# Rows of causal maxima issued by ACT on its own queue in place of SP

## The edit

The step `rows` leaves SP's list. ACT issues the same three DMAs itself, at the end of the step `mT`, after waiting for its own copy to be complete.

```diff
 STAGE1_SP = """
-    f_stack:0 f_stack:1 minus:0 a_stack:0 rows:0.0-1 a_stack:1 rows:0.2-3 rows:1.0-3 f_stack:2 f_stack:3
+    f_stack:0 f_stack:1 minus:0 a_stack:0 a_stack:1 f_stack:2 f_stack:3
 """
@@ SP
-            def max_rows(n, g):
-
-                sp.wait_ge(a_mT_done, NG * n + g + 1)
-                for i in range(PARTS):
-                    sp.dma_start(qs[n][MROW + i:MROW + i + 1, g * HG:(g + 1) * HG, :],
-                                 a_mrows[g % 2][i * HG:(i + 1) * HG, :]).then_inc(a_mrow[g], 16)
-
@@ ACT, a_turned_max(n, g)
                 act.activation(a_mrows[g % 2][:, :], ps_misc[:, :].bitcast(BF16)[0:PARTS * HG, 0:SEQ],
                                ACT.Copy).then_inc(a_mT_done, 1)
+                act.wait_ge(a_mT_done, gi + 1)
+                for i in range(PARTS):
+                    act.dma_start(qs[n][MROW + i:MROW + i + 1, g * HG:(g + 1) * HG, :],
+                                  a_mrows[g % 2][i * HG:(i + 1) * HG, :]).then_inc(a_mrow[g], 16)
```

More of the change, by code:

```diff
@@ L448, in _ @@
                     spill_and_stack("a", n, A_PASS[n])
-                if step == "rows":
-                    max_rows(n, i)
         @block.gpsimd
```

## What the kernel has to compute

```python
qkv = x @ in_proj_w.T + in_proj_b
scores = jnp.einsum('bqhd,bkhd->bhqk', q, k) * d ** (-0.5)
scores = jnp.where(_mask(s)[None, None], -jnp.inf, scores)     # causal
attn = jax.nn.softmax(scores, axis=-1)
ctx = jnp.einsum('bhqk,bkhd->bqhd', attn, v).reshape(b, s, e)
return ctx @ out_proj_w.T + out_proj_b
```

```python
x = x + 0.5 * _L0_ffn_ref(_layernorm(x), ...)     # f pass: attention without a mask, l2 norms, gelu
x = x + _L0_attn_ref(_layernorm(x), ...)          # a pass: causal attention
x = x + 0.5 * _L0_ffn_ref(_layernorm(x), ...)     # f pass
x = x + 0.5 * _L1_ffn_ref(_layernorm(x), ...)
x = x + _L1_attn_ref(_layernorm(x), ...)
x = x + 0.5 * _L1_ffn_ref(_layernorm(x), ...)
```

## The kernel as it stood

| | |
|---|---|
| median of 3 runs | 552.23 us (551.74 to 555.54) |
| profiled execution: its time, its span | 554.84 us, 552.9 us |
| spans of the 8 cores | 538.1 to 552.9 us |
| busy PE, DVE, ACT, POOL | 385.7, 418.2, 312.4, 175.6 us |
| DMA, all on one dynamic queue | 22.19 MB, 17.7% of 16 engines' span |

### Profiler output for the unedited kernel

The page is one execution under the profiler, slowest core; times in us unless marked ns, Lnnn a source line. Parts: engine busy times, 40 slices in busy tenths (PEclk is TensorE's granted clock), DMA queues, the critical chain, the costliest instruction groups (busy, mean ns, idle before and its releaser), DMA issues. The chain is left out here.

```text
span 552.9 us, 6893 instructions; the slowest of 8 cores (538.1 to 552.9 us)
## 1 busy us (share of the span) xinstructions
PE 385.7 (70%) x2063; PEld 164.7 (30%) x2063; DVE 418.2 (76%) x968; ACT 312.4 (57%) x781; POOL 175.6 (32%) x244
## 2 busy tenths in 40 slices
PE   0448798787979559978678787883565818487665
PEld 0222113121434234533222121222244403164344
DVE  6788999997887437671699768978788699835874
ACT  1129999997364235666689868992143623333233
POOL 6300711120123202434011101014445499814552
PEclk9859999897969879999899978996587755678589
DMA  4152055005301610003600460000200000000001
GB/s 112 56 132 59 0 136 101 1 30 136 64 2 59 139 34 3 3 1 106 126 0 2 117 113 0 2 1 0 57 2 0 0 0 1 1 0 2 0 1 38
DMA packets 16142, 22.61 MB, mean 41 GB/s; under 512 B 3271, under 2 KB 13386, under 8 KB 15242
## 3 DMA queue, kind: packets, MB, share of 16 engines
q1 hardware_dynamic: 16106, 22.19, 17.7%
HBM read 16.74 MB, written 5.24 MB: 40 GB/s over the span
## 5 line engine op out<-in xcount | busy, mean ns | idle before, releaser
L585 ACT ACTIVATE exps<-scores_ring,f_negmax 128x512 f32<-128x512 f32 x256 | 172.3, 704 | 23.1 <-DVE f_negmax L773 22.2
L773 DVE TENSOR_REDUCE f_negmax<-scores_ring 128x1 f32<-128x512 f32 x256 | 160.1, 679 | 27.5 <-PE scores_ring L967 26.1
L967 PE MATMUL scores_ring<-qs,ks 125*128 125x512 bf16 x256 | 91.7, 407 | 38.7 <-ACT exps L585 28.9
L859 DVE TENSOR_REDUCE a_mx<-bank 128x1 f32<-128x128 f32 (+3 forms) x128 | 56.7, 485 | 32.4 <-PE bank L1004 31.8
L982 PE MATMUL bank<-exps,f_vs 128*32 128x512 f32 x512 | 70.9, 639 | 0.1
L502 POOL TENSOR_TENSOR f_vs<-f_v,f_inv 128x64 f32<-128x64 f32 x32 | 9.4, 294 | 169.5 <-DVE f_inv L780 169.5
L967 PEld LDWEIGHTS scores_ring<-qs,ks 125*128 125x128 bf16 x256 | 21.7, 98 | 132.9 <-ACT exps L585 109.7
L653 ACT ACTIVATE exps<-scores_ring 128x896 f32<-128x896 f32 (+1 forms) x64 | 42.4, 701 | 32.3 <-PE scores_ring L1027 31.8
L585 ACT ACTIVATION_READ_ACCUMULATOR exps<-scores_ring,f_negmax 128x1 f32 x256 | 56.8, 222 | 0.0
L1002 PE MATMUL bank<-ks,qs 125*128 125x128 bf16 (+3 forms) x128 | 36.5, 324 | 6.2 <-DVE a_mx L859 3.4
L1027 PE MATMUL scores_ring<-qs,ks 128*128 128x512 bf16 (+3 forms) x128 | 28.1, 320 | 15.0 <-DMA qs<-a_mrows 10.8
(11 more groups left out here) (229 smaller groups left out, 708.9 us busy)
## 6 DMA issues: line engine op xcount, KB each, us to landing
ks<-scratch_k SPq DMA_DIRECT2D x36, 96.0 KB
qs<-scratch_q SPq DMA_DIRECT2D x12, 288.0 KB
ks<-scratch_k SPq DMA_DIRECT2D x18, 192.0 KB
qs<-scratch_q SPq DMA_DIRECT2D x6, 576.0 KB
scratch_q<-parts_q SPq DMA_DIRECT2D x6, 384.0 KB, 3.1
scratch_k<-parts_k SPq DMA_DIRECT2D x18, 128.0 KB
x<-in_L_attn_x SPq DMA_DIRECT2D x2, 256.0 KB, 3.8
out<-x SPq DMA_DIRECT2D x2, 256.0 KB, 2.3
```

What stands on the lines that cost most here:

```text
L585: act.activation(pt[q % NBUF][:, j, i * SEQ:(i + 1) * SEQ], ps_ring[:, r % RING, :], ACT.Exp, bias=f_negmax[:, r % 16:r % 16 + 1], accum_o ...
L773: dve.tensor_reduce(f_negmax[:, r % 16:r % 16 + 1], ps_ring[:, r % RING, :], AX.X, ALU.max, negate=True).then_inc(f_max_done, 1)
L859: dve.tensor_reduce(a_mx[:, g % 2, t, h:h + 1], ps_max[i][:, 0:(t + 1) * P], AX.X, ALU.max).then_inc(a_max_done, 1)
L967: pe.matmul(ps_ring[:, r % RING, :], ks[b][0:MROW, h, kb * P:(kb + 1) * P], qs[b][0:MROW, h, :], start=True, stop=True).then_inc(f_sc_pe, 1)
```

## Timing with the edit

Run time went up by 1.0%.

| | before | after |
|---|---|---|
| median | 553.19 us (551.74 to 555.54, 4 runs) | 558.91 us (554.66 to 560.71, 4 runs) |
| ratio, 95% interval | | 1.0105 (1.0067 to 1.0144) |
| profiled execution: time, span | 554.84, 552.9 us (core 7) | 560.71, 558.3 us (core 6) |
| spans of the cores | 538.1 to 552.9 us | 543.4 to 558.3 us |

What follows compares the result with a forecast made beforehand. PE was taken to set the pace in the causal attention, busy 13.69 of 15 us. The sum 552.2 - 9.8 + 4.8 = 547.2 us, slightly less for gaps, gave 546.8 us, range 541.5 to 551.5.

Steps and rivals of the forecast that it cites:

- That one wait of 10.8 us could be attacked: Causal attention, first sequence, group 2: rows issued by ACT skip SP's backlog, removing about 9.8 us of PE's 10.83 us wait.
- That each issue would hold ACT as long as it held SP: After ACT's eight maxima copies: 24 issues of 573 ns plus waits for the copies, about 15.4 us in pieces of 1.9.
- That about 30% of this would reach PE, 4.8 us: Causal attention: ACT idles over a third of the stage, so only 4.8 us of its 15.4 us price reaches PE.
- the gelu, in whose gaps I had expected a piece to vanish: Near two copies, gaps of the gelu and attention sums swallow ACT's piece whole, making the total a little under 547.2 us.
- The way to a slower end: Rows still wait behind the stacking on shared DMA engines, all ACT's pieces reach PE: about 8 us added, 560 us; chance 0.05.

## Review

### Why the prediction was wrong

**The cause.** The change lost because issuing on ACT stops ACT. Three issues of 0.58 us after each of its eight copies of the maxima hold it for about 1.88 us each time, 15 us in all. ACT stands between PE's scores and PE's next work, so most of that became time of PE. With no transfer moved and only ACT held as long by copies of a constant, the kernel took 563.05 us against 551.73: the price is 11.3 us, and 7 to 14 us by the interval of the ratio. The time from the copy for group 2 of the first sequence to the next copy, which holds the one long wait, became 5.6 us shorter. The difference, 5.7 us, is the change as measured, 558.91 against 553.19 us; that it fits so closely is in part luck, with an interval so wide.

**That one wait of 10.8 us could be attacked: right, but over-sized.** I took the wait for the rows of group 2 to be that for SP, busy with a stacking of 2.3 MB ahead of them, and said that on ACT's own queue about 1 us of it would stay. The stretch from that copy to the next became 5.6 us shorter and not 9.8, and PE still waited 3.0 to 6.3 us. On ACT's own queue the rows still came late beside the stacking: PE went on 6.4 to 9.7 us after their last issue had ended. With the last half of the stacking held back until the rows had landed, the wait was at most 1.7 us and the stretch 9.9 us shorter than before. The Trainium skill has the same in "DMA: Bandwidth & Descriptors", Rules for kernel authors: transfers issued from several engines run on the same 16 DMA engines and interleave, so that spreading them saves issue time alone. These runs agree with that rule. This error alone would not have spoiled the forecast: 552.2 - 5.6 + 4.8 is 551.4 us, just inside the range.

**That each issue would hold ACT as long as it held SP: right.** The forecast was 1.9 us for a group; the exps after it waited 1.88 us.

**That about 30% of this would reach PE, 4.8 us: wrong, and this is the step that failed.** It measured 11.3 us, about three quarters. I had gone by an average, ACT being idle for over a third of the stage. But ACT's idle time lies where PE has not delivered yet, and a pause is hidden only if such a gap follows it before anything that PE, or an engine ahead of PE, waits for. Behind the copies of groups 1 and 3 of the first sequence a gap did follow, and the times to the next copy stayed at 11.0 and 9.4 us. Behind group 0 of both sequences and groups 1 and 2 of the second it was not hidden, and these times grew by 2.1, 3.5, 2.1 and 1.7 us, 9.4 us in all; the rest of the price lies outside them and is not explained. Behind the first copy stands the gelu, in whose gaps I had expected a piece to vanish. But VectorE waited for it, 2.85 us and not 0.39 (core 7), before its next row maxima, and PE waited for these, 3.38 us and not 0.92.

**What was not in the sum at all: the clock.** Behind the copy for group 0 of the second sequence the time to the next copy grew by 3.5 us for a pause of 1.88 us. PE stood for 2.17 us, and then the granted clock was 0.56, near the level of 1.2 GHz, for the next 3.5 us, so that eight value products took 1.94 us and not 1.07. With one transfer in place of three, the pause was 0.8 us, PE stood for 1.09 us, the products took 1.07 us and the time grew by only 0.9 us. In the kernel with the stacking held back, PE stood for 2.17 us at the same place on every core, but on three of the eight the clock stayed at 1.00; there the growth was 2.0 us, and on the others 3.5 to 3.6. So the pause alone costs 2.0 us and the fall of the clock 1.5 us, and what decides whether it falls is open. The Trainium skill has PE's clock at 1.2 GHz when idle and 2.4 GHz when busy in "TensorE: Matmul & The Clock Gate", What's actually happening; the windows here agree on the two levels, though a stand of 2.17 us was followed by either.

**The way to a slower end** that I named was all of ACT's pieces reaching PE and nothing gained, at 560 us, a chance of 0.05. The time came near it, but by other terms: three quarters of the pieces reached PE, and more than half of the forecast gain was there. The 8 us of that sentence do not fit my own sum either, which has 15.4 us for all of the pieces and so about 567.6 us; that 560 lay so near the measured 558.91 is luck.

**What separates the two halves.** With the rows of group 2 of the first sequence alone on ACT the kernel took 549.15 us against 551.73, ratio 0.9942 (0.9908 to 0.9977), and the times between the other copies kept their old lengths. With all eight groups on ACT but one transfer for each, it took 546.79 us, ratio 0.9918 (0.9883 to 0.9953); about 3 us of its gain over the change came from rows that landed sooner, most of the rest with the shorter pauses. Both are faster than the kernel before, with the rows on ACT's queue. The direction of the result hung mainly on how long ACT is held, not on whose queue it is.

### What to carry to other kernels

To issue on a compute engine costs that engine's time for each issue, so count issues, merge them, and move only those whose wait is in the profile. Price the pause at each place from the steps that stand next in the engine's list, not by its average idle share; where TensorE is left standing, a fall of its clock can come on top. A second queue takes small transfers past the issuing engine's backlog, but here they still came late beside the bytes in flight.

### What the runs showed of the hardware

- A pause grew by more than itself: 1.88 us on ACT cost 3.5 us between two copies, as PE came back at a granted clock of 0.56 after standing for 2.17 us; after 1.09 us of standing the same products ran at their full speed. The same stand of 2.17 us left the clock at 1.00 on three cores of the kernel with the stacking held back, and cost 2.0 us there.
- A long wait went with a lower clock. Around PE's wait of 8.3 to 11.2 us for the rows the granted clock was 0.71 to 0.78 and PE was busy for 11.2 to 12.3 us; with the wait cut to at most 1.7 us, seven of eight cores had 1.00 and did the same matmuls in 9.9 to 10.1 us.
- An issue took ACT 580 ns for one row of 4 KB, and 728 ns for all three rows in one transfer (medians). The longest issue on ACT's queue took 1036 to 1484 ns on every core of the four kernels that use it, and where the timelines were read it lies in the first set. What makes it so, and whether it delayed the rows in the kernel that moved one group, is open.
